# A two-layer attention and expert-mixture kernel: layer 0 routes and mixes its two batches apart

### What is the reference?

```python
h = _layernorm(x) * (1 + ca) + sa              # layer 0
x = x + ga * L0_attn(h, Wq, Wk, Wv, Wo)        # 16 heads, causal softmax
h = _layernorm(x) * (1 + cb) + sb
scores = h @ gate_w.T + gate_b + bias          # 8 experts
top_scores, top_idx = top_k(scores, 2)
gates = softmax(top_scores)
y = silu(h @ w1[e].T + b1[e]) @ w2[e].T + b2[e]   # hidden width 176, for the 2 chosen e
x = x + gb * sum_of_2(gates * y)
h = _layernorm(x) * (1 + ca1) + sa1            # layer 1: attention in the same way,
...                                            # then 16 experts, 4 chosen, gated hidden width 256
```

### What was edited?

Layer 0 is split by batch. Each batch of 512 tokens gets its own table of (512 * 2 - 8) // 128 + 8 = 15 tiles, 30 in all; its own rows in memory to gather from and its own result rows. Batch 0 is normalised, routed and given its tables while batch 1's last attention group is being finished. Between the steps of the tile loop, which is now unrolled for layer 0, every engine does other work at fixed steps: batch 1's norm, routing and tables (steps 0 to 11), layer 1's modulation (9 to 14), the gathers and weighing of batch 0's results (from step 22), layer 1's norm and turn for batch 0 and its first four projections (steps 28 to 32). Batch 1's results are gathered and weighed inside layer 1, among the first maxima of its scores. To make room in the accumulators, each of the four tile stages has one bank in layer 0 instead of two, so a stage waits for the tile directly before it.

```diff
-SLOTS_T = [(T * k - e) // P + e for e, k in zip(EXPERTS, TOPK)]
+PART = (S * TOPK[0] - EXPERTS[0]) // P + EXPERTS[0]
+SLOTS_T = [B * PART, (T * TOPK[1] - EXPERTS[1]) // P + EXPERTS[1]]
...
-        gate_bank = [ps[6], ps[0]]
+        columns_bank = [ps[7], ps[0]]
+        rows_bank = [[ps[6], ps[7]], [ps[2], ps[1]]]
+        gate_bank = [[ps[3], ps[3]], [ps[6], ps[0]]]
+
+        def rank_room(b):
+            return ps[3][:, 128 + 32 * b:160 + 32 * b]
+
+        def count_room(b):
+            return ps[3][:, 192 + 8 * b:200 + 8 * b]
+
+        def table_room(b):
+            return ps[3][:, 208 + MT[0] * b:208 + MT[0] * (b + 1)]
+
+        def project_bank(l, m):
+            return ps[2 - m] if l == 0 else ps[2 + m]
+
+        def stage_bank(l, stage, off):
+
+            return ps[4 + stage] if l == 0 else ps[2 * stage + off % 2]
...
+            def gather_result(n):
+
+                nc.gpsimd.indirect_dma_start(
+                    out=acc_in[0][:, n % TOPK[0], n // TOPK[0], :], out_offset=None, in_=results[n // half_results][:, :],
+                    in_offset=bass.IndirectOffsetOnAxis(ap=slot_u[:, n:n + 1], axis=0)
+                ).then_inc(acc_loaded[n // (2 * TOPK[0])], 16)
...
+                    pool.wait_ge(first_stored, 16)
+                    pool.wait_ge(tokens_ready, 1)
+                    for i in range(SLOTS_T[0]):
+                        if i == 3:
+                            inverse_root(0, 1, 1)
+                        if i == PART:
+                            pool.wait_ge(rows_stored, 16)
+                            pool.wait_ge(tokens_ready, B)
+                        if i == PART + 7:
+                            for r in range(4):
+                                pool.wait_ge(y_kept[r], 16 * len(range(r, PART, 4)))
+                        if i in (PART + 7, PART + 9):
+                            for n in range((i - PART - 7) * 2, (i - PART - 7) * 2 + 4):
+                                gather_result(n)
+                        if i == PART + 12:
+                            inverse_root(1, 0, 0)
+                        gather(i)
+                    continue
...
+                    for s in range(SLOTS_T[0] + 3):
+                        act_step(0, s)
+                        if s == 3:
+                            move_transposed(0, 2, [1])
+                        if s == 7:
+                            exponents_of_gates()
+                        if s == 13:
+                            move_modulation(1)
+                        if s == PART + 13:
+                            move_transposed(1, 0, [0])
+                            act.wait_ge(qkb_done, 1)
+                            act.wait_ge(rows_kept, 32)
+                        if s >= PART + 14:
+                            move_fill(1, s - PART - 14)
+                    continue
...
+                    combine(0, 2)
+                    maxima(0, 0)
+                    maxima(0, 1)
+                    combine(0, 3)
+                    statistics(1, 0, 1)
+                    for c in range(2, NA):
+                        maxima(0, c)
+                    split_maxima(0)
+                    normalise(1, 0, 1, measured=True)
+                    split_fill(1, 6)
+                    move_maxima(0)
+                    maxima(1, 0)
+                    split_fill(1, 7)
+                    maxima(1, 1)
+                    split_fill(1, 8)
+                    maxima(1, 2)
+                    split_fill(1, 9)
...
+                    choose(0)
+                    context(NG - 1)
+                    slots_of_batch(0)
+                    dve.wait_ge(brows_ready, 48)
+                    mark_places(0)
+                    tiles_of_experts(PART)
+                    residual(1)
+                    table_of_batch(0)
+                    statistics(0, 1, 1)
...
+                        dve_step(0, s)
+                        if s == 0:
+                            centre(1, measured=True)
+                        if s == 1:
+                            second_norm(1)
+                        if s == 5:
+                            choose(1)
+                            gates_in()
+                        if s == 7:
+                            slots_of_batch(1)
+                        if s == 8:
+                            mark_places(1)
+                            tiles_of_experts(PART)
+                        if s == 9:
+                            gates_out()
+                        if s == 11:
+                            table_of_batch(1)
+                        if s == 12:
+                            modulation_columns(1)
+                            link(nc.vector.tensor_scalar(qkb4[:, 0:2], qkb[:, 0:2], HD ** -0.5, None, ALU.mult))
+                            nc.vector.tensor_copy(qkb4[:, 2:4], qkb[:, 2:4]).then_inc(qkb_done, 1)
+                        if s == 14:
+                            modulation_rows(1)
+                        if s == PART + 7:
+                            combine(0, 0)
+                        if s == PART + 10:
+                            combine(0, 1)
+                            statistics(1, 0, 0)
+                        if s == PART + 12:
+                            normalise(1, 0, 0, measured=True)
+                        if s >= PART + 14:
+                            split_fill(1, s - PART - 14)
...
+                    weigh_values(NG - 1, (0,))
+                    turn_batch(0, 2, 0, tok_ready[0], 1)
+                    weigh_values(NG - 1, (1, 2, 3))
+                    gates(0)
+                    turn_context(NG - 1)
+                    ranks(batch_tiles[0], rank_room(0), count_room(0))
+                    turn_batch(0, 1, 1, ctx_ready[0], NG // B)
+                    project(0, 1)
+                    places(batch_tiles[0], table_room(0))
...
+                reuse = 1 if l == 0 else 2
...
-                    if i >= 2:
-                        pe.wait_ge(xT_sb[l], i - 1)
+                    if i >= reuse:
+                        pe.wait_ge(xT_sb[l], i + 1 - reuse)
                     for k in range(KD):
-                        last = nc.tensor.transpose(ps[off % 2][:, k * P:(k + 1) * P], xt[:, r, k * P:(k + 1) * P], ident)
+                        last = nc.tensor.transpose(stage_bank(l, 0, off)[:, k * P:(k + 1) * P], xt[:, r, k * P:(k + 1) * P], ident)
                     last.then_inc(xT_ps[l], 1)
...
+                    if l == 0 and s == PART + 1:
+                        pe.wait_ge(slots_ready, B)
                     pe_step(0, s)
+                    if l == 1:
+                        continue
+                    if s == 3:
+                        turn_batch(0, 2, 1, tok_ready[0], 1)
+                    if s == 4:
+                        gates(1)
+                    if s == 6:
+                        ranks(batch_tiles[1], rank_room(1), count_room(1))
+                    if s == 9:
+                        modulation_columns(1)
+                    if s == 10:
+                        places(batch_tiles[1], table_room(1))
+                    if s == 12:
+                        modulation_rows(1)
+                    if s == PART + 13:
+                        pe.wait_ge(mod_sb[1], 1)
+                        pe.wait_ge(rows_read, 4)
+                        turn_batch(1, 0, 0, xhat_ready[1], TB)
+                    if s == PART + 14:
+                        pe.wait_ge(ld_wqkv[1], 16)
+                    if s >= PART + 14:
+                        fill(1, s - PART - 14)
```

More of the change, by code:

```diff
@@ L470, in zero_sums @@
             def zero_sums(l):
-                nc.sync.dma_start(xs[l][T:T + P, :], zeros[:, :]).then_inc(zeroed, 16)
-                for a in range(2 if l == 1 else 0):
+                if l == 0:
+                    for b in range(B):
+                        nc.sync.dma_start(halves[b][S:S + P, :], zeros[:, :]).then_inc(zeroed, 16)
+                    return
+                nc.sync.dma_start(tokens_dram[T:T + P, :], zeros[:, :]).then_inc(zeroed, 16)
+                for a in range(2):
                     nc.sync.dma_start(acc[a][:, :].rearrange("(t p) c -> p t c", p=P),
@@ L501, in _ @@
                         spread_rows(0)
+                    if l == 0 and g == 5:
+                        load_biases()
                 if l == 0:
+                    sp.wait_ge(set_up, 1)
+                    zero_sums(0)
+                    zero_sums(1)
                     nc.sync.dma_start(big[:, 0:spare], dram["moe0"]).then_inc(ld_w_lo[0], 16)
[L504 to L515, removed]
+                    lay_bias_rows()
+                    store_rows(0)
                     sp.wait_ge(wo_ps[0], NT // 4)
@@ L580, in _ @@
                 if l == 1:
+                    for r in range(4):
+                        pool.wait_ge(y_kept[r], TILES[0][r])
+                    for n in range(half_results, 2 * half_results):
+                        gather_result(n)
                     inverse_root(1, 0, 1)
```

(133 more changed lines are left out.)

619 lines of the change are left out of this document (313 added, 306 removed).

### What did one profiled run look like?

The page is one execution under the profiler, slowest core; times in us unless marked ns, Lnnn a source line. Parts: engine busy times, 40 slices in busy tenths (PEclk is TensorE's granted clock), DMA queues, the critical chain, the costliest instruction groups (busy, mean ns, idle before and its releaser), DMA issues.

```text
span 643.2 us, 9621 instructions
## 1 busy us (share of the span) xinstructions
PE 507.5 (79%) x3124; PEld 333.3 (52%) x3124; DVE 362.3 (56%) x831; ACT 241.7 (38%) x530; POOL 229.3 (36%) x233
## 2 busy tenths in 40 slices
PE   4878879997749992257889798744699999999960
PEld 3454546555437981135446465444456666666640
DVE  3539687544652332484977863489754444444425
ACT  1415556652112331030456465423344444444430
POOL 2213022001042424522301700050457777777650
PEclk9979899989567997595989999965799999999995
DMA  8687152162144432278543903450134454444436
GB/s 291 89 100 98 13 127 41 48 260 105 49 137 143 125 99 82 82 93 111 111 48 50 279 36 136 196 234 33 50 58 77 81 83 74 80 78 79 66 45 199
DMA packets 35136, 67.31 MB, mean 105 GB/s; under 512 B 6900, under 2 KB 27844, under 8 KB 34200
## 3 DMA queue, kind: packets, MB, share of 16 engines
q0 software_dynamic: 14496, 31.08, 27.1%
q1 hardware_dynamic: 20312, 35.64, 18.2%
q10 hardware_dynamic: 288, 0.05, 0.0%
HBM read 38.93 MB, written 14.96 MB: 84 GB/s over the span
## 4 chain that ended last, share of the span: by engine, by line
PE 60%; DVE 17%; DMA 11%; issue 5%; ACT 3%; POOL 3%; SPq 1%; POOLq 0%; DVEq 0%; ACTq 0%
PE bank L1619 15%; PE bank L1640 9%; PE bank L1484 5%; PE bank L1454 4%; DVE mx L1034 4%; DMA big<-mT 4%; PE bank L1434 4%; PE bank L1601 2%; PE bank L1372 2%; PE bank L1628 2%; PE bank L1616 2%; PE bank L1587 2%; PE bank L1404 2%; PE bank L1410 2%; PE bank L1357 2%
## 5 line engine op out<-in xcount | busy, mean ns | idle before, releaser
L1034 DVE TENSOR_REDUCE mx<-bank 128x4 f32<-128x512 f32 (+2 forms) x96 | 97.9, 1040 | 41.2 <-PE bank L1437 40.7
L755 ACT ACTIVATE ptm<-bank 128x512 f32<-128x512 f32 x160 | 92.5, 597 | 61.0 <-PE bank L1457 57.9
L1619 PE MATMUL bank<-big,ptm 128*128 x280 | 110.7, 519 | 0.0
L629 POOL DMA_INDIRECT ptm<-token_rows,token x70 | 69.1, 987 | 91.5 <-DVE token L1239 47.9
L638 POOL DMA_INDIRECT sums<-ptm,token x47 | 74.4, 1583 | 31.3 <-ACT ptm L832 29.6
L1434 PE MATMUL bank<-big 96*128 96x128 bf16 (+3 forms) x256 | 64.3, 317 | 22.3 <-DMA big<-parts 15.5
L431 POOL DMA_DIRECT2D big<-parts x72 | 38.8, 546 | 120.8 <-DVE parts L960 70.7
L1454 PE MATMUL bank<-big 98*128 98x128 bf16 (+3 forms) x256 | 67.5, 308 | 12.2 <-DMA big<-mT 7.5
L1640 PE MATMUL bank<-big,ptm 128*128 (+1 forms) x280 | 72.6, 382 | 0.0
L1619 PEld LDWEIGHTS bank<-big,ptm 128*128 128x128 f32 x280 | 51.9, 200 | 25.7 <-issue 23.2
L1285 DVE TENSOR_SCALAR tok<-bank 128x256 f32<-128x256 f32 x47 | 20.0, 425 | 78.4 <-PE bank L1619 78.4
(11 more groups left out here) (177 smaller groups left out, 819.7 us busy)
## 6 DMA issues: line engine op xcount, KB each, us to landing
big<-parts POOLq DMA_DIRECT2D x72, 128.0 KB, 5.8
big<-in_moe_dram SPq DMA_DIRECT2D x1, 6144.0 KB, 19.2
big<-in_moe_dram POOLq DMA_DIRECT2D x1, 4096.0 KB, 16.2
big<-in_moe_dram SPq DMA_DIRECT2D x1, 3456.0 KB, 11.2
big<-parts SPq DMA_DIRECT2D x24, 128.0 KB, 5.3
results<-ptm SPq DMA_DIRECT2D x23, 128.0 KB, 1.7
sums<-zeros SPq DMA_DIRECT2D x2, 1152.0 KB, 7.5
modbc<-modulation_rows SPq DMA_DIRECT2D x2, 1024.0 KB, 9.8
```

The source lines that it names most:

```text
L629: nc.gpsimd.indirect_dma_start(out=xt[:, i % 4, :], out_offset=None, in_=xs[l][:, :], in_offset=bass.IndirectOffsetOnAxis(ap=token[:, i:i ...
L755: nc.scalar.activation(dst, src, ACT.Exp).then_inc(b_exp[l], 1)
L1034: nc.vector.tensor_reduce(mx[:, g % 2, :].rearrange("p (j i) -> p j i", j=HG)[:, j0:j0 + n, i], a_view(c), AX.X, ALU.max).then_inc(a_max[l ...
L1619: last = nc.tensor.matmul(dst, xtT[:, off % 2, k, :], moe_w1(l, k, e), start=False, stop=(k == KD - 1))
```

### What were the times without the change?

| what | us |
|---|---|
| three timed runs: median | 645.24 |
| lowest, highest | 643.04, 649.08 |
| profiled execution: span | 643.2 |
| PE busy (PEld beside it) | 507.5 (333.3) |
| DVE busy | 362.3 |
| ACT busy | 241.7 |
| POOL busy | 229.3 |
| layer 0's tiles, first stage of the first to the last product | about 186 to 245 |

### Faster or slower?

Run time went up by 0.85%.

| | median, us | runs | ratio to the kernel before (95% interval) |
|---|---|---|---|
| kernel before | 644.69 | 6 | |
| changed kernel | 649.44 | 6 | 1.0085 (1.0050 to 1.0121) |

The change makes the kernel 0.85% slower, about 5.5 us. The forecast was 628 us. The trace of the changed kernel is of the slowest of its six runs (652.26 us).

What follows compares the result with a forecast made beforehand. TensorE was taken to bound the kernel only in part, with serial chains before and after layer 0's tiles. 10 us won up to the first scores plus 7 at the first maxima's transfer made 17: 628 us, range 610 to 648.

Steps and rivals of the forecast that it cites:

- the routing: Between layer 0's attention and the first tile: about 20 of the 39.3 us of residual, norm, routing and first gather stay exposed.
- the loop and the first score: Layer 0's tile loop through layer 1's first scores: 134 us after the change, against 144.1 before, counting the exposed routing.
- The steps: Layer 0's tile loop: seven tiles added, 33 steps instead of 26, 70 us.
- the delay by the work between them: Between tiles: batch 1's routing, the modulation, batch 0's gathers and four projections delay the loop by 35 us.
- the slow start: At the start of the tile loop: 5 us for TensorE's slow clock.
- The sum up to the first scores: From the end of layer 0's attention to layer 1's first scores: 134 us, against 144.1 before, so 10 us won.
- the last projections: Behind the tile loop, before layer 1's first scores: 4 us for the last two fills.
- The step that failed: Layer 1's start: batch 1's mixing and normalising leaves the path, so the first maxima's transfer starts some 7 us earlier again.
- The rival that was named: Tile loop: VectorE work holds up single-buffered tiles, TensorE falls to half clock, 33 steps cost 45 us more, 658 us; slower: 0.15.

### Why was the prediction wrong?

The forecast was 628 us (610 to 648), faster by 17 us; the changed kernel took 649.4 us, 0.85% more than the kernel before.

**The main cause of the outcome:** the split saved what it was to save, 17.8 us in routing and 33.5 us between the last tile and layer 1's first score, and paid more for it. Layer 0's tile loop grew by 45.2 us (59.3 to 104.5), and layer 1's start, from its first score to the scores by key of the second head group, by 12.0 (38.3 to 50.3). In the loop TensorE is the bound (busy 90.0 of 104.5 us): its busy time rose by 34.4 us, of which seven tiles are 14.8 by the step of 2.12 us and the work put between the tiles some 15.7 (an estimate from its lengths on the chain). The forecast had counted both. What made a loss of the gain is order: in two places an instruction of one batch stood in a queue ahead of work of the other batch that could run. With the inverse root for layer 1's norm issued two tile gathers later, the kernel took 645.3 us; with the first maxima taken ahead of batch 1's mixing and projections, 643.0 us; with both, 641.6 us, 0.8% below the kernel before (ratio 0.9921, 0.9897 to 0.9946), where the change as it is lies 0.85% above. So these two places cost 1.64%, some 10.6 us; without them some 5 of the forecast's 17 us are won. The seven tiles would weigh as much: eight tiles more in the kernel before cost 13.7 us (11.4 to 16.0).

**Right: the routing.** About 20 us were to stay exposed ahead of the first tile; 20.2 did.

**Right within a few us, in part by luck: the loop and the first score.** The steps, the delay by the work between them and the slow start were to take 110 us in the loop (70, 35 and 5); it took 104.5. The parts differ more than the sum: 30 tiles at 2.12 us are 63.6, where the forecast counted 33 full steps; the work in between was some 15.7 us, and TensorE idled 14.5, together 30 against 35; some 11 are left for tiles at the lower clock, against 5. The sum up to the first scores was 134 us and came out at 138.0. Behind the loop 4 us were forecast for the last projections and 13.3 passed, because the wait for the projections to be spread over the partitions was left out: TensorE stood 8.20 us for it after the last projection.

**The step that failed: that batch 1's mixing and normalising "no longer stands ahead of those scores", and that the transfer of the first maxima would therefore start some 7 us earlier still.** The row that the forecast took for the first maxima (323.5 before) is the second head group's, and that transfer ran 4.5 us later than before (328.0). The premise was wrong at both ends. In the kernel before, batch 1's mixing did not stand ahead of the first scores either: it ran on VectorE while TensorE waited 9.61 us for the spreading, and TensorE stood 0.62 us for batch 1's rows, so there was little to win. In the changed kernel it stood right behind the first score: VectorE waited for batch 1's rows and mixed ahead of the first maximum, and TensorE, which stood 12.5 us for VectorE in three waits, turned batch 1's rows and projected ahead of turning the maxima. The stretch forecast 7 us shorter was 12.0 longer; that is 19 of the forecast's 21 us of error. With the order alone changed, the second group's scores by key began 6.4 us earlier (329.9 against 336.3) and the timed median fell by the same 6.4 us. What the rest of the 12 us comes from is not shown. Batch 1's rows were turned at 305 in either order, and the scores by key stand behind its projections by the program's order and shared accumulators, though the first two head groups belong to batch 0. Plain loads in place of batch 1's indirect gathers did not settle it: one took 7.43 us to land, the first rows came no sooner after the last tile (14.7 us, against 14.5), and the kernel took 652.4 us.

**The rival that was named** had VectorE's work idle TensorE until it fell to half its clock for 33 steps, 658 us. The direction was right and the mechanism small: the granted clock over the loop was 0.92, and TensorE idled 14.5 us in it. Of these 10.1 were three waits for gathered rows, and some 2.1 short waits for copies by VectorE and ScalarE. The largest wait, 6.40 us, came from GpSimd: the inverse root waited 8.89 us for VectorE, and the gather behind it waited too. The Trainium skill, page "PSUM — Partial Sum Buffer", section "Engine vs sequencer instructions", states that the queues of ScalarE, VectorE and GpSimd are strict first in, first out; the trace agrees, with that 8.89 us in the queue. With the inverse root moved two gathers back, the wait for rows vanished and 2.79 us for VectorE appeared, so 4 us were won and not 8.

**What stays open:** the cost of batch 0's eight result gathers in the loop. Plain loads in their place took 648.8 us, 3.4 more than without that exchange, but they were issued too late, and VectorE waited for them. What the inserted TensorE work, some 16 us, would have cost elsewhere was not tried. Nor was the loop with two banks for each tile stage: with one, the step between undisturbed tiles stayed 2.12 us, and what it costs beside the other work is not known.

### What carries over to other kernels?

Work moved into a loop is free only on an engine that idles there: here TensorE's busy time in the loop rose by 34.4 us (extra tiles and moved work), and the loop by 45.2. Before a chain is moved, see whether anything waits for it: batch 1's mixing held TensorE up for 0.62 us before. When it is moved, follow it to where it stands next in each queue it uses: behind the first score it came with 12.0 us more for layer 1's start, and 6.4 of them came back by order alone. A wait on another engine (an inverse root, a mixing) in the queue that issues gathers should stand behind the gathers that could already go; here that gave 4 us.

### What did the runs show of the hardware that was not expected?

The same transfer size landed very differently by where it stood: in the kernel before a result gather on the chain landed in 2.73 us (DMA share 0.32 meanwhile), while in the changed kernel, beside the spreading (DMA share 1.05 meanwhile), the last one took 6.61 us and a plain load of the same size in its place 7.43 us (share 1.13). And GpSimd stood 3.37 us between issuing six spreading transfers and the first result gather of batch 1 with no wait that the profile names (3.28 to 3.33 us in four other runs); what it did there was not found out.
